# The last feed-forward chunk of the local transformer: its gate, up and down products go to four PSUM banks, not to one in turn

### Which function is being tuned?

```python
def ffn_layer(x, g, bln, W1, b1, W2, b2):
    mu = x.mean(-1, keepdims=True)
    var = ((x - mu) ** 2).mean(-1, keepdims=True)
    xn = (x - mu) / jnp.sqrt(var + 1e-05) * g + bln
    hg = xn @ W1 + b1
    a, gate = jnp.split(hg, 2, -1)
    return a * jax.nn.gelu(gate, approximate=False) @ W2 + b2
for i in range(DEPTH):          # DEPTH = 6, inner width int(128*4*2/3) = 341
    x = attn_layer(shift_tokens(x), Wqkv[i], q_scale[i], k_scale[i], Wo[i]) + x
    x = ffn_layer(shift_tokens(x), ln_g[i], ln_b[i], W1[i], b1[i], W2[i], b2[i]) + x
...
x = x + _L0_ffn_ref(...)        # the six layers above
x = x + _L1_attn_ref(...)       # gated linear attention, heads 4, chunks of 64
x = x + _L1_ffn_ref(_L1_cond2_ref(x, ...), ...)   # experts chosen by type, then a mixture of 8
```

### What was edited?

For the last chunk alone the products go to banks of their own: gate parts 0, 1, 2 to banks 0, 1, 2, up parts 0, 1, 2 to banks 3, 0, 1, and the down products to bank 2. PE then waits for the attention to be done with banks 0, 1 and 2 once, before the first gate product, and no longer for each result to be taken. The first up product still waits for all three gate results to be taken, and the first down product for all three gated results. The experts' first write to bank 2 or 3 (`late_pe`, `down`, n = 0) now waits for the last addition of the local block's result; before, the first write to bank 3 (r = 6) did. The chunks 0 to 22 stay as they were.

```diff
--- before.py
+++ after.py
@@ -1129,6 +1129,12 @@
             c, step = divmod(u - FFN_FIRST - F_DOWN - 2, FFN_EVERY)
             return c if step == 0 and 0 <= c < DEPTH * NCH else None
 
+        LAST_BANKS = {F_GATE: 0, F_GATE + 1: 1, F_GATE + 2: 2, F_UP: 3, F_UP + 1: 0, F_UP + 2: 1, F_DOWN: 2}
+
+        def ffn_bank(c, step):
+
+            return bank[LAST_BANKS[step]] if c == DEPTH * NCH - 1 else ffn_ps
+
         def projections(u, place):
 
             for t in range(max(u - L_PROJ - 2, 0), u - L_PROJ + 1):
@@ -1278,18 +1284,21 @@
                     if j == 0:
                         pe.wait_ge(s.wffn_loaded, l * 48 + 16)
                         pe.wait_ge(s.lf_xn, c + 1)
-                    else:
+                        if c == DEPTH * NCH - 1:
+                            pe.wait_ge(a.normed, LOCAL)
+                            pe.wait_ge(a.qkT_moved, TICKS + LOCAL)
+                    elif c < DEPTH * NCH - 1:
                         pe.wait_ge(s.lf_gate, 3 * c + j)
-                    pe.matmul(ffn_ps[0:w, :], w1[:, INNER + o:INNER + o + w], xn[:, :], start=True, stop=True)\
+                    pe.matmul(ffn_bank(c, step)[0:w, :], w1[:, INNER + o:INNER + o + w], xn[:, :], start=True, stop=True)\
                         .then_inc(s.lf_h, 1)
                 j = step - F_UP
                 if 0 <= j < 3:
                     o, w = FCH[j]
                     if j == 0:
                         pe.wait_ge(s.lf_gate, 3 * c + 3)
-                    else:
+                    elif c < DEPTH * NCH - 1:
                         pe.wait_ge(s.lf_gated, 3 * c + j)
-                    pe.matmul(ffn_ps[0:w, :], w1[:, o:o + w], xn[:, :], start=True, stop=True).then_inc(s.lf_h, 1)
+                    pe.matmul(ffn_bank(c, step)[0:w, :], w1[:, o:o + w], xn[:, :], start=True, stop=True).then_inc(s.lf_h, 1)
                 if 0 <= step - F_DOWN < 2:
                     down(c, step - F_DOWN)
 
@@ -1298,7 +1307,7 @@
                 if j == 0:
                     pe.wait_ge(s.lf_gated, 3 * c + 3)
                     pe.wait_ge(s.wffn_loaded, l * 48 + 48)
-                mm = pe.matmul(ffn_ps[:, :], w2[0:w, j, :], hg[j][0:w, :], start=(j == 0), stop=(j == 2))
+                mm = pe.matmul(ffn_bank(c, F_DOWN)[:, :], w2[0:w, j, :], hg[j][0:w, :], start=(j == 0), stop=(j == 2))
                 if j == 2:
                     mm.then_inc(s.lf_y, 1)
 
@@ -1373,7 +1382,7 @@
                     dve.wait_ge(s.lf_h, 6 * c + j + 1)
                     if c:
                         dve.wait_ge(s.lf_gated, 3 * c)
-                    dve.tensor_scalar(gl[j][0:w, :], ffn_ps[0:w, :], cols[0:w, col:col + 1], None, ALU.add)\
+                    dve.tensor_scalar(gl[j][0:w, :], ffn_bank(c, step)[0:w, :], cols[0:w, col:col + 1], None, ALU.add)\
                         .then_inc(s.lf_gate, 1)
                 j = step - F_UP
                 if 0 <= j < 3:
@@ -1382,13 +1391,13 @@
                     dve.wait_ge(s.lf_gelu, 3 * c + j + 1)
                     if c and j == 0:
                         dve.wait_ge(s.lf_y, c)
-                    dve.scalar_tensor_tensor(hg[j][0:w, :], ffn_ps[0:w, :], cols[0:w, col:col + 1], gl[j][0:w, :],
+                    dve.scalar_tensor_tensor(hg[j][0:w, :], ffn_bank(c, step)[0:w, :], cols[0:w, col:col + 1], gl[j][0:w, :],
                                              ALU.add, ALU.mult).then_inc(s.lf_gated, 1)
 
             def state(c):
                 l, at = c // NCH, slice(c % NCH * CW, (c % NCH + 1) * CW)
                 dve.wait_ge(s.lf_y, c + 1)
-                dve.scalar_tensor_tensor(ZT[:, at], ffn_ps[:, :], cols[:, R_B2 + l:R_B2 + l + 1], ZT[:, at],
+                dve.scalar_tensor_tensor(ZT[:, at], ffn_bank(c, F_DOWN)[:, :], cols[:, R_B2 + l:R_B2 + l + 1], ZT[:, at],
                                          ALU.add, ALU.add).then_inc(s.lf_state, 1)
 
             def add(t):
@@ -1931,7 +1940,7 @@
                 pe.wait_ge(s.e_relu, n + 1)
                 if r == 0 and i:
                     pe.wait_ge(s.e_copied, 2 * i - 1)
-                if r == 6 and i == 0:
+                if r == 0 and i == 0:
                     pe.wait_ge(s.x_final, NCH)
                 if r == 6 and i:
                     pe.wait_ge(s.e_copied, 2 * i)
```

### Where does the old version spend its time?

The page is one execution under the profiler, slowest core; times in us unless marked ns, Lnnn a source line. Parts: engine busy times, 40 slices in busy tenths (PEclk is TensorE's granted clock), DMA queues, the critical chain, the costliest instruction groups (busy, mean ns, idle before and its releaser), DMA issues.

```text
span 2537.4 us, 98073 instructions
## 1 busy us (share of the span) xinstructions
PE 2410.0 (95%) x36438; PEld 1707.4 (67%) x36442; DVE 1996.4 (79%) x4388; ACT 1882.4 (74%) x6630; POOL 1765.7 (70%) x1605
## 2 busy tenths in 40 slices
PE   7999888879999999999999999999999999799999
PEld 6888555546666666666766666666666766377874
DVE  5555699978888888888888888888888888555644
ACT  4777799868888888888888888888888888533323
POOL 1888888488888888888888878888888888122200
PEclk9999999999999999999999999999999999899999
DMA  4001210021112111211112111211121111100000
GB/s 123 15 15 15 51 14 14 10 85 36 32 34 67 38 36 33 58 42 42 34 45 55 42 32 34 66 39 36 34 58 42 42 33 34 30 1 1 1 1 17
DMA packets 177876, 91.06 MB, mean 36 GB/s; under 512 B 40974, under 2 KB 174328, under 8 KB 177408
## 3 DMA queue, kind: packets, MB, share of 16 engines
q1 hardware_dynamic: 168574, 80.42, 11.8%
q0 software_dynamic: 8192, 4.21, 1.4%
q10 hardware_dynamic: 642, 0.15, 0.0%
HBM read 30.57 MB, written 3.76 MB: 14 GB/s over the span
## 4 chain that ended last, share of the span: by engine, by line
PE 82%; DVE 9%; issue 5%; POOL 2%; ACT 1%; SPq 0%; DMA 0%; DVEq 0%; POOLq 0%; ACTq 0%
PE bank L1191 13%; PE bank L1208 9%; PE scores L1243 7%; PE bank L1254 7%; PE bank L1198 6%; PE scores L1225 6%; PE bank L1180 3%; PE bank L1283 3%; PE bank L1301 2%; PE bank L639 2%; PE bank L1292 2%; PE scores L1219 2%; DVE rg_prod L1011 2%; PE scores L671 2%; PE bank L1925 1%
## 5 line engine op out<-in xcount | busy, mean ns | idle before, releaser
L1627 POOL TENSOR_TENSOR rs<-ssc,neg_half 128x8 f32<-128x8 f32 x384 | 643.5, 1676 | 38.9 <-DVE ssc L1447 38.9
L1617 POOL TENSOR_TENSOR t_pair<-qn_pair,tabs 128x512 f32<-128x512 f32 x384 | 488.7, 1273 | 12.3 <-DVE qn_pair L1435 11.6
L1555 ACT ACTIVATE pr<-scores,negmax 128x64 f32<-128x64 f32 x1536 | 460.3, 311 | 48.8 <-DVE negmax L1455 23.9
L1607 POOL TENSOR_TENSOR pr<-pr,rec 128x256 f32<-128x256 f32 x384 | 235.1, 612 | 282.4 <-DVE rec L1427 282.4
L1191 PE MATMUL bank<-wqk,xs 128*128 128x512 f32 x768 | 402.5, 606 | 12.4 <-DVE qn_pair L1435 11.3
L1555 ACT ACTIVATION_READ_ACCUMULATOR pr<-scores,negmax 128x1 f32 x1536 | 311.1, 203 | 0.0
L1083 POOL DMA_INDIRECT rg_win<-rg_images,share_down x256 | 256.6, 1002 | 70.3 <-issue 55.2
L1443 DVE TENSOR_REDUCE ss<-sq 128x8 f32<-128x512 f32 x384 | 260.9, 679 | 33.4 <-ACT sq L1578 32.4
L1435 DVE TENSOR_TENSOR qn_pair<-bank,rs 128x512 f32<-128x512 f32 x384 | 257.1, 670 | 27.1 <-POOL rs L1627 26.9
L1546 ACT COPY vt<-bank 128x256 f32<-128x256 f32 x361 | 135.1, 374 | 188.0 <-issue 186.9
L1208 PE MATMUL bank<-oT,wo 128*128 128x128 f32 x1536 | 266.2, 296 | 0.0
(11 more groups left out here) (313 smaller groups left out, 5503.2 us busy)
## 6 DMA issues: line engine op xcount, KB each, us to landing
rg_prod<-vt SPq DMA_DIRECT2D x1536, 32.0 KB, 1.9
wqk<-in_L_ffn_Wqkv SPq DMA_DIRECT2D x20, 256.0 KB
rg_win<-rg_images,share_down POOLq DMA_INDIRECT x256
wv<-in_L_ffn_Wqkv SPq DMA_DIRECT2D x20, 128.0 KB
wo<-in_L_ffn_Wo SPq DMA_DIRECT2D x20, 128.0 KB
w<-in_L_ffn_W SPq DMA_DIRECT2D x6, 341.0 KB
rg_images<-rg_prod SPq DMA_DIRECT2D x1, 1625.0 KB, 8.6
ZT<-in_x SPq DMA_DIRECT2D x4, 256.0 KB, 4.1
```

Of the source, the lines that this page charges most:

```text
L1555: ex = act.activation(pr[t % 2][:, h * BAND:(h + 1) * BAND], sl_ps[:, h // 2, h % 2 * BAND:(h % 2 + 1) * BAND], ACT.Exp, bias=negmax[t % 2 ...
L1617: pool.tensor_tensor(t2[t % 2][:, :].rearrange("p (i h f e) -> p i h f e", i=2, h=GH, f=2), qn[t % 2][:, :].rearrange("p (i h f e) -> p i ...
L1627: pool.tensor_tensor(rs[t % 2][:, :], ssc[t % 2][:, :], neg_half[:, 0:8], ALU.pow)\
```

### How long did it take before?

| | |
|---|---|
| time, median of 3 runs | 2540.86 us (2536.29 to 2541.15) |
| the profiled execution | 2539.16 us, span 2537.4 us |
| PE, PEld busy | 2410.0 us (95%), 1707.4 us (67%) |
| DVE, ACT, POOL busy | 1996.4 us (79%), 1882.4 us (74%), 1765.7 us (70%) |
| last attention projection / last chunk's first product | 2183 us / near 2190 us |
| last chunk's gate, up and down products | from 2201.78 to about 2228 us |
| mean granted clock of TensorE | 0.989 |

### What happened to the run time?

Run time stayed within half a per cent, down by 0.26%.

| | before | after |
|---|---|---|
| time, median of 11 runs | 2538.18 us (2536.1 to 2541.15) | 2531.39 us (2530.28 to 2534.1) |
| ratio to before | | 0.9974 (95% interval 0.9965 to 0.9983) |
| the profiled execution | 2539.16 us, span 2537.4 us | 2530.31 us, span 2528.5 us |
| mean granted clock | 0.989 | 0.991 |

The change made the kernel 6.8 us (0.27%) faster by the medians, 6.6 us by the means, with which the ratio agrees. About 5 us of that are the waits that it removes. The rest is the granted clock of TensorE, which is low for a shorter time in the changed stage.

The account below looks back on a forecast made before the run. No engine is full; PE and DVE wait on each other through one bank. Earlier gate and up results start the first down product near 2219.1, not 2222.34, 3.2 us in all: 2537.6 us against 2540.86, range 2532.5 to 2541.5.

Parts of the forecast that it names:

- Gate products: Last chunk's three gate products run back to back at the low clock; DVE's next step moves up about 1.7 us.
- hides the second product: Gates: DVE has linear-attention work between the first two results, so having the second product earlier brings nothing.
- the GELUs don't move: After the gate products: the GELUs start behind a table load, so their start stays where it was.
- Up products, up to the masking: Linear attention's two products come earlier at about 2.0 us each; DVE gets their result near 2216.9, not 2218.98.
- Last up product: DVE takes the last two up results without a wait between; first down product near 2219.1, not 2222.34.
- the right alternative: Last chunk: denser work brings the full clock back some microseconds earlier, making the gain about 5 us.
- The strongest way to slower: TensorE stays at the lower clock for some eight more products, 1.0 us extra each: 2545.7 us; slower 0.06.
- one chain without other slack: Behind the first down product: PE and DVE work has no other slack, so the 3.2 us gain stays.

Follow-up runs that it names:

- the two filled kernels: Kernel before with ten extra unread TensorE products in PE's idle time, 2534.17 us; changed kernel with eight such products, 2528.94 us.

### Why was the prediction wrong: it saw the removed waits at the gates and at the last up product, and put the path through the up products at almost nothing?

**The cause of the measured outcome.** The kernel became 6.8 us faster (2538.18 to 2531.39 us, ratio 0.9974 with an interval of 0.9965 to 0.9983), and about 5 us of it are the waits for DVE to empty the one bank. That is shown by the pair of kernels in which unread products kept TensorE at its full clock: from the first gate product to the first down product the one with a single bank took 17.29 us, the one with four banks 12.36 us, 4.93 us less; by the medians of the whole kernels it is 5.2 us, by their means 3.9 us. What is left when both kernels have the full clock is TensorE's granted clock: 1.6 us by the medians (6.8 less 5.2), 2.7 us by the means (6.6 less 3.9), and 2.7 and 3.6 us by the two pairs of profiles (7.64 and 8.48, less 4.93).

**The forecast was 3.2 us faster, 2537.6 us, with 2532.5 us as the lower bound.** The time is 1.1 us below the range. About 2.7 us of the 6.2 us between forecast and result is the starting figure: the 2540.86 us of three runs became 2538.18 us with eleven, and with that start the range would have held the time. That part is bad luck. The other 3.5 us is gain that was sized too small, and it is no luck: the gain is over twice the forecast. The likeliest case, within 0.2%, had 0.70; what came, faster by over 0.2%, had 0.24.

**Gate products: forecast 1.7 us, measured 2.19 at the low clock.** From the first gate product to the step of the linear attention that DVE does after the third gate result it was 8.58 us before, and 6.39 us with own banks for the gates alone and again in a second profile of the changed kernel. In the first profile of the changed kernel it was 5.44 us, 3.14 less, since there the full clock happened to last through the gates. With both kernels at the full clock it was 1.28 us. The forecast added three times the 2.06 us of a single product. Back to back, three take 5.46 us, not 6.2. With that DVE finds the third result ready behind the second and takes both in 1.40 us. That DVE's own work between the first two results hides the second product was right, and so was that the GELUs don't move: at the low clock they start 7.96 us after the first gate product before the change and 7.95 us after it in the changed kernel.

**Up products, up to the masking: forecast 0.4 us more. This is the step that failed.** It let the linear attention's two products meet the low clock, 2.0 us each, when they come earlier, and so had most of what the waits free here lost again. They ran in 0.86 and 0.88 us, and the stretch from that step of DVE to its masking of the linear attention's first scores became 3.22 us shorter (8.64 to 5.42 us). Of this 2.38 us is the wait itself, measured with both kernels at the full clock (7.24 and 4.86 us). The rows of the kernel before show it:

```profile
...
2212.34 1.67 DVE L1809 TENSOR_SCALAR wqk<-qr_pair,headmask 128x512 f32<-128x512 f32 x4
...
2213.92 0.75 DVE L1385 SCALAR_TENSOR_TENSOR rg_prod<-bank,cols,rg_prod 128x512 f32<-128x512 f32 x1
...
2214.72 2.08 PE L1292 MATMUL bank<-rg_prod,w 128*128 128x512 f32 x2 [2.15 <-DVE rg_prod L1385]
...
```

With one bank, up part 1 starts only when DVE has taken part 0, and DVE takes part 0 last, behind 1.7 us of its own head products; then part 1, the two products of the linear attention and the masking follow in a row. With banks of their own, part 1 and, at the full clock, the first of those two are done before that, and the second waits for DVE's head products alone. The other 0.84 us is the clock.

**Last up product: forecast 1.1 us, measured 1.28.** The step was right: from the masking to the first down product it goes from 3.34 to 2.06 us in every kernel in which the up parts have their banks. The clock was at its full level in this stretch in all these profiles.

**The clock.** The forecast named the right alternative, that denser work brings the full clock back earlier, and gave it 5 us in all; the result lies above that. It did not reckon with the full clock still being there when the gates start, as in one of the two profiles. In the first profile of before TensorE is at 1.2 GHz from 2200.5 to 2217.5 us, while its products come one by one with 0.8 to 2.2 us of idle between them; the full clock, 2.4 GHz, returns inside the first stretch without a gap (up part 1 from 2214.72 us and what follows). In the changed kernel it returns at 2209.0 us in one profile, inside the pair of up products, and at 2206.6 us in the other, at the end of the three gate products. With the up part alone changed it returns at 2212.4 us, inside the pair of up products that starts at 2208.70. The Trainium skill, "TensorE: Matmul & The Clock Gate", section "What's actually happening", has the low clock as the default which activity lifts, and the moment of the change not tied to the kernel's start; the traces agree, as every return in this stage falls in or just behind closely packed work, and its place differs between two profiles of the same kernel. The same page's section "A second HAM failure mode: psum-queue depth-cycling" describes short idle times between groups of matmuls that make the clock swing. The 0.84 and 0.90 us waits for DVE in the kernel before are such idle times, but there the clock did not swing: it stayed low through all three gate products.

**Why halves of the change may not add up.** The up part alone brought 4.9 us by the medians and the gate part alone 0.3 us (2538.02 beside 2538.34 us, within the noise), 5.2 together, while both at once bring 6.8. The gap of 1.6 us is itself within the noise of these times; the profile shows a way in which it can come about. With the gates alone, PE won 2.19 us, got the full clock back, and then idled 3.1 us behind up part 0, because that part still shared its bank. The clock fell, and the linear attention's two products took 1.92 and 1.90 us instead of 1.51 and 1.03. In a second profile of the kernel before they took 1.92 and 1.91 us as well, so how much of this loss belongs to the change is open.

**The strongest way to slower**, a low clock for some eight products more, did not come: the low stretch that holds the gate products or follows them lasts 17.1 and 20.5 us in the two profiles of the kernel before, 3.4 and 6.8 us in those of the changed kernel. The reading that what follows is one chain without other slack held: the first down product came 9.08 us earlier and the last output copy 8.86 us earlier.

What stays open: the clock's true share, between 1.6 us and 3.6 us by the readings above. By the medians the low clock costs the kernel before 4.2 us and the changed one 2.5 us; by the ratio it costs the kernel before 5.3 us. The 95% intervals of the two filled kernels reach some 2.3 and 3.4 us to either side. Waits and clock also work on each other: the wait at the gates is worth 1.28 us at the full clock and 2.19 us at the low one, so 4.9 us is the price of the waits with the clock held up, not at every clock.

### What carries over to other kernels?

Where an engine stops behind another to reuse one bank, don't price the wait from the product's own length: follow what else stands in the reader's queue ahead of the emptying, and what stands in the writer's queue behind the next product. Here the bank held back not only up part 1 but two products of the next stage, and that stretch held the largest share of the waits (2.38 of 4.93 us). In a stage where TensorE idles often, price each product at both clocks. Here the change that packed all products was worth more than its waits; the one that packed only the gates met the low clock again in the next gap, in its one profile.

### What did the runs show of the hardware that was not expected?

- Three products of two passes with 512 columns each, at the low clock: 2.05 us for one alone, 5.46 us for three in a row, so about 1.7 us for each further one. At the full clock 1.10 us alone and 2.81 us for three.
- With the gate products alone in banks of their own the clock came back near 2209.4 us and fell again near 2212.8 us, less than 2 us after PE had gone idle (up part 0 ended at 2211.2 us). In the changed kernel it stayed full over an idle time of 2.35 us ahead of the gates in one profile and fell in it in the other. An idle time of this length may or may not cost the clock.
- Eight to ten products that nobody reads, about 0.9 us each, in idle time of PE made the kernel before 4.2 us faster by the medians (5.3 by the ratio) and the changed one 2.5 us faster (2531.39 to 2528.94 us; taken in different sets of runs).
